# Opening of a fused attention and expert kernel: two key units taken chunk by chunk, joined small inputs, and a new order of loads and projections

## The edit

Four small inputs (identity, gate weight, expert bias, tie mask) become one array of 232 words a partition, and the positions, inverse frequencies and norm weights become another of 332; seven small loads become two. The loads are issued in another order. The first two key units are made together: for each of the four weight chunks, all products of that chunk for both tiles, with matmuls on constant data (FILLS) put between; the first value unit goes chunk by chunk too. The buffers of the split row tiles rotate otherwise. The lists of TensorE, ScalarE, VectorE and GpSimd are in a new order through the projection stage; the steps are the same ones.

```diff
+EARLY, LATE = KT + HALF + 2 * HD, P + DC * E + E + E * E
...
-SLOT = {i: (2 if i in (OWN, LAST) else i % 2 if i < OWN else (i - 1) % 2) for i in range(KT)}
+ROTATING = [i for i in range(1, KT) if i not in (OWN, LAST)]
+SLOT = {i: 1 + ROTATING.index(i) % 2 if i in ROTATING else 0 for i in range(KT)}
...
-    ("k", 0), ("k", 1), ("v", 0), ("v", 1), ("k", 2), ("k", 3), ("v", 2), ("v", 3), ("q", 0), ("v", 4), ("k", 4),
-    ("k", 5), ("v", 5), ("k", 6), ("k", 7), ("v", 6), ("q", 1), ("k", 8), ("v", 7), ("q", 2), ("v", 8), ("k", 9),
+    ("k", 0), ("k", 1), ("v", 0), ("k", 2), ("v", 1), ("k", 3), ("v", 2), ("v", 3), ("v", 4), ("q", 0), ("k", 4),
+    ("v", 5), ("k", 5), ("k", 6), ("k", 7), ("v", 6), ("q", 1), ("k", 8), ("v", 7), ("q", 2), ("v", 8), ("k", 9),
...
-WARM_UP = 9
+WARM_UP = 11
+FILLS = ((1, 3, 0), (2, 0, 2), (0, 0, 0), (3, 0, 0))
...
+        first = sb("first", [P, EARLY])
+        posi = first[:, 0:KT].bitcast(I32)
+        invf = first[:, KT:KT + HALF]
+        normw = first[:, KT + HALF:EARLY].rearrange("p (k d) -> p k d", k=2)
+        second = sb("second", [P, LATE])
+        idt = second[:, 0:P]
+        gatew = second[:, P:P + DC * E].rearrange("p (c e) -> p c e", c=DC)
+        ebias = second[:, P + DC * E:P + DC * E + E]
+        earlier = second[:, P + DC * E + E:LATE].rearrange("p (a b) -> p a b", a=E)
...
                 load_c(0)
-                for c in range(DC):
+                sp.dma_start(wraw[0][:, 0], wk[:, 0]).then_inc(wk_loaded[0], 16)
+                load_c(1)
+                for c in range(1, DC):
                     sp.dma_start(wraw[0][:, c], wk[:, c]).then_inc(wk_loaded[c], 16)
-                sp.dma_start(posi[:, :], pos).then_inc(const_loaded, 16)
-                sp.dma_start(invf[:, :], inv_freq).then_inc(const_loaded, 16)
-                load_c(1)
-                sp.dma_start(nw[:, :, 0, :], normw).then_inc(nw_loaded, 16)
+                load_c(2)
                 for c in range(DC):
                     sp.dma_start(wraw[1][:, c], wv[:, c]).then_inc(wv_loaded[c], 16)
+                    if c == 0:
+                        sp.dma_start(first[:, :], early).then_inc(first_loaded, 16)
+                load_c(3)
                 sp.dma_start(xres[:, :], x[:, 0]).then_inc(x_loaded[0], 16)
-                sp.dma_start(idt[:, :], ident).then_inc(idt_loaded, 16)
-                load_c(2)
+                sp.dma_start(second[:, :], late).then_inc(second_loaded, 16)
                 load_wq(0)
-                load_c(3)
                 sp.dma_start(xring[:, 1], x[:, 1]).then_inc(x_loaded[1], 16)
                 load_wq(1)
-                sp.dma_start(gatew[:, :, :], gate).then_inc(small_loaded, 16)
-                sp.dma_start(ebias[:, :], expert_bias).then_inc(small_loaded, 16)
-                sp.dma_start(earlier[:, :, :], before).then_inc(small_loaded, 16)
                 load_c(4)
...
-                    if kind == "q" or (kind, i) == ("v", 0):
-                        pe.wait_ge(w_high, DC * (2 if kind == "v" else 3 + i))
+                    if kind == "q":
+                        pe.wait_ge(w_high, DC * (3 + i))
...
-                        elif (kind, i) == ("v", 0):
-                            pe.wait_ge(wv_low[c % 2], c // 2 + 1)
...
                 def first_keys():
 
-                    ps, weights = bank("k", 0), wkv[:, 0]
-                    high, low = st[:, SLOT[0], 0], st[:, SLOT[0], 1]
-                    pe.wait_ge(st_high, 1)
+                    weights = wkv[:, 0]
                     for c in range(DC):
-                        pe.wait_ge(w_high, c + 1)
-                        pe.matmul(ps, high[:, c], weights[:, 0, c], start=(c == 0), stop=False)
+                        for i in range(2):
+                            idle(ps_p[-1], FILLS[c][i])
+                            pe.wait_ge(st_high, i + 1)
+                            pe.wait_ge(w_high, c + 1)
+                            pe.matmul(bank("k", i), st[:, SLOT[i], 0, c], weights[:, 0, c], start=(c == 0), stop=False)
+                            pe.wait_ge(st_low, i + 1)
+                            pe.matmul(bank("k", i), st[:, SLOT[i], 1, c], weights[:, 0, c], start=False, stop=False)
+                        idle(ps_p[-1], FILLS[c][2])
+                        pe.wait_ge(w_low, c + 1)
+                        for i in range(2):
+                            mm = pe.matmul(bank("k", i), st[:, SLOT[i], 0, c], weights[:, 1, c],
+                                           start=False, stop=(c == DC - 1))
+                            if c == DC - 1:
+                                mm.then_inc(unit_mm, 1)
+
+                def first_values():
+
+                    weights = wkv[:, 1]
                     pe.wait_ge(st_low, 1)
                     for c in range(DC):
-                        pe.matmul(ps, low[:, c], weights[:, 0, c], start=False, stop=False)
-                        pe.wait_ge(w_low, c + 1)
-                        mm = pe.matmul(ps, high[:, c], weights[:, 1, c], start=False, stop=(c == DC - 1))
-                    mm.then_inc(unit_mm, 1)
+                        pe.wait_ge(w_high, DC + c + 1)
+                        pe.matmul(bank("v", 0), st[:, SLOT[0], 0, c], weights[:, 0, c], start=(c == 0), stop=False)
+                        pe.matmul(bank("v", 0), st[:, SLOT[0], 1, c], weights[:, 0, c], start=False, stop=False)
+                        pe.wait_ge(wv_low[c % 2], c // 2 + 1)
+                        mm = pe.matmul(bank("v", 0), st[:, SLOT[0], 0, c], weights[:, 1, c],
+                                       start=False, stop=(c == DC - 1))
+                    mm.then_inc(v_mm, 1)
...
-                    (project, "k", 1), (project, "v", 0), (project, "v", 1), (turn_x, 0), (project, "k", 2),
-                    (project, "k", 3), (project, "v", 2), (turn_x, 1), (turn, "k", 0), (turn, "k", 1),
-                    (project, "v", 3), (project, "q", 0), (project, "v", 4), (project, "k", 4), (project, "k", 5),
...
+                    (first_values,), (project, "k", 2), (project, "v", 1), (turn_x, 0), (turn, "k", 0),
+                    (project, "k", 3), (project, "v", 2), (project, "v", 3), (turn, "k", 1), (project, "v", 4),
+                    (project, "q", 0), (project, "k", 4), (turn, "k", 2), (turn_x, 1), (project, "v", 5),
+                    (project, "k", 5), (turn, "k", 3), (project, "k", 6), (turn, "q", 0), (project, "k", 7),
+                    (project, "v", 6), (project, "q", 1), (maxima, 0, 0), (turn, "k", 4), (turn, "k", 5),
...
+                    (high, 0), (key_weights_high, 0), (key_weights_high, 1), (high, 1), (key_weights_high, 2),
+                    (high, 2), (key_weights_high, 3), (value_weights_high, 0), (value_weights_high, 1),
+                    (squares, "k", 0), (value_weights_high, 2), (value_weights_high, 3), (sines, 0),
+                    (squares, "k", 1), (normed, "k", 0), (query_weights_high, 0, 0), (value_high, 0),
+                    (squares, "k", 2), (query_weights_high, 0, 1), (normed, "k", 1), (high, 3),
+                    (query_weights_high, 0, 2), (high, 4), (query_weights_high, 0, 3), (value_high, 1),
+                    (normed, "k", 2), (squares, "k", 3), (high, 5), (sines, 1), (turned_high, "k", 0),
...
-                    (value_weights_low, 1), (value_weights_low, 3), (rms, "k", 0), (rsqrt, 0), (rms, "k", 1),
-                    (key_tables, 0), (direct, "k", 0), (query_weights_low, 0, 1), (key_tables, 1), (rsqrt, 1),
...
+                    (value_weights_low, 1), (rms, "k", 0), (value_weights_low, 3), (rsqrt, 0), (key_tables, 0),
+                    (rms, "k", 1), (direct, "k", 0), (key_tables, 1), (query_weights_low, 0, 1), (direct, "k", 1),
...
-                    (low, 0), (key_weights_low, 0), (key_weights_low, 1), (key_weights_low, 2),
-                    (key_weights_low, 3), (angles, 0, 0, 3), (low, 1), (angles, 0, 3, 4), (value_weights_low, 0),
-                    (angles, 0, 4, 6), (value_weights_low, 2), (angles, 0, 6, 7), (statistics, 0),
...
+                    (key_weights_low, 0), (low, 0), (low, 1), (key_weights_low, 1), (key_weights_low, 2),
+                    (key_weights_low, 3), (low, 2), (angles, 0, 0, 3), (value_weights_low, 0), (angles, 0, 3, 4),
+                    (angles, 0, 4, 6), (value_weights_low, 2), (angles, 0, 6, 7), (statistics, 0), (angles, 0, 7, 8),
```

More of the change, by code:

```diff
@@ L117, in used_count, with build @@
     return (KT - 1) * g + max(kt, 1)
-def build(nc, x, ctxt, pos, wk, wv, wq, wo, normw, inv_freq, ident, wexp, sw13, sw2, gate, expert_bias, before, out):
+def build(nc, x, ctxt, early, wk, wv, wq, wo, late, wexp, sw13, sw2, out):
     with ExitStack() as top:
@@ L142, in build @@
         xres = sb("xres", [P, D])
-        idt = sb("idt", [P, P])
+        first = sb("first", [P, EARLY])
[7 more added lines that the diff above has]
+        earlier = second[:, P + DC * E + E:LATE].rearrange("p (a b) -> p a b", a=E)
         ones = sb("ones", [P, P])
```

(108 more changed lines are left out.)

36 lines of the change are left out of this document (removed).

## The computation

```python
# x (2,512,512), ctx (2,1024,512); 16 query heads, 4 key/value heads of 128
h = layernorm(x)
q = rope(rms_norm(h @ Wq.T) * qw);  kv_in = concat([ctx, h])     # 1536 keys
k = rope(rms_norm(kv_in @ Wk.T) * kw);  v = kv_in @ Wv.T
x = x + softmax(q @ k.T / sqrt(128)) @ v @ Wo.T
y = layernorm(x)                                                 # FFN
s = sigmoid(y @ gate.T); top 2 of 8 experts by s + bias
x = x + shared_swiglu(y) + sum over the 2 experts of swiglu(y * s_e)   # hidden 352
```

## The kernel as it stood

| what | value |
|---|---|
| time, median of 3 (lowest to highest) | 256.21 us (254.38 to 280.75) |
| the profiled execution: its time, its span | 254.62 us, 252.8 us |
| busy share: TensorE, VectorE, ScalarE, GpSimd | 94%, 71%, 57%, 60% |
| chain that ended last | TensorE 67%, GpSimd 11%, VectorE 7%, DMA 7% |
| TensorE clock in the 40 slices | 0.9, 0.7, 0.7, then 0.9 or more to the end |

### One profiled run, no edit

How to read it: one execution, slowest core, us unless ns; L and a number is a source line. 1 busy time by engine, 2 the same in 40 slices (tenths; PEclk the granted TensorE clock), 3 DMA queues, 4 the chain that set the end, 5 groups by cost and what they waited for, 6 DMA issues and landing times.

```text
span 252.8 us, 3901 instructions; the slowest of 8 cores (247.5 to 252.8 us)
## 1 busy us (share of the span) xinstructions
PE 237.9 (94%) x1244; PEld 189.4 (75%) x1244; DVE 179.0 (71%) x285; ACT 143.8 (57%) x403; POOL 152.9 (60%) x162
## 2 busy tenths in 40 slices
PE   7399979997998999998999999999999999999995
PEld 4277868885886888886888876787777667688884
DVE  2369798866839785688677576997698766377743
ACT  4266946478774968737556644665457756444220
POOL 1048999967988899614876654579446965222000
PEclk9779999999999999999999999999999999999999
DMA  6899516006000000005999900407999899800001
GB/s 159 170 290 288 137 41 181 29 3 249 0 1 3 0 0 0 4 0 158 194 215 219 282 15 4 166 0 120 157 153 223 173 146 155 167 0 3 0 3 41
DMA packets 8451, 26.22 MB, mean 104 GB/s; under 512 B 1392, under 2 KB 2032, under 8 KB 6768
## 3 DMA queue, kind: packets, MB, share of 16 engines
q0 software_dynamic: 1152, 9.44, 23.3%
q1 hardware_dynamic: 7280, 16.54, 21.4%
HBM read 35.15 MB, written 0.26 MB: 140 GB/s over the span
## 4 chain that ended last, share of the span: by engine, by line
PE 67%; POOL 11%; DVE 7%; DMA 7%; issue 3%; ACT 2%; SPq 2%; DVEq 0%; POOLq 0%; ACTq 0%
PE banks L576 4%; PE banks L463 4%; PE banks L469 4%; PE banks L472 4%; PE banks L701 4%; PE banks L531 4%; DMA kv_plain<-in_wv 4%; PE banks L552 4%; PE banks L553 4%; PE banks L551 4%; PE banks L605 4%; PE banks L574 4%; PE banks L573 4%; PE banks L559 4%; POOL work_plain L966 3%
## 5 line engine op out<-in xcount | busy, mean ns | idle before, releaser
L1059 POOL TENSOR_TENSOR work<-work_plain,work 128x512 fp32r<-128x512 f32 x48 | 63.1, 1320 | 34.0 <-ACT work L910 28.5
L907 ACT ACTIVATE work_plain<-banks 128x512 f32<-128x512 f32 x48 | 28.9, 601 | 37.0 <-PE banks L559 34.4
L1189 DVE TENSOR_REDUCE mx<-banks 128x1 f32<-128x512 f32 (+1 forms) x48 | 31.7, 685 | 17.3 <-PE banks L531 17.3
L463 PE MATMUL banks<-work 128*128 128x512 f32 x108 | 30.4, 402 | 1.1 <-ACT work L782 1.1
L469 PE MATMUL banks<-work 128*128 128x512 f32 x108 | 29.5, 392 | 0.3 <-DVE work L1132 0.3
L472 PE MATMUL banks<-work 128*128 128x512 f32 x108 | 29.2, 390 | 0.0
L910 ACT ACTIVATE work<-banks 128x512 fp32r<-128x512 f32 x48 | 28.7, 598 | 0.0
L1002 POOL TENSOR_TENSOR work_plain<-work_plain 128x512 f32<-128x512 f32 x16 | 24.2, 1514 | 3.3 <-ACT work_plain L843 1.6
L843 ACT ACTIVATE work_plain<-banks,rr 128x128 f32<-128x128 f32 x64 | 18.4, 378 | 10.5 <-POOL rr L993 9.3
L1259 DVE TENSOR_TENSOR banks<-banks,work_plain 128x512 f32<-128x512 f32 x35 | 24.0, 687 | 0.3
L469 PEld LDWEIGHTS banks<-work 128*128 128x128 f32 x108 | 20.2, 188 | 5.1 <-DVE work L1132 0.7
(11 more groups left out here) (158 smaller groups left out, 528.5 us busy)
## 6 DMA issues: line engine op xcount, KB each, us to landing
kv<-in_wexp POOLq DMA_DIRECT2D x6, 1152.0 KB, 18.8
kv_plain<-in_wq SPq DMA_DIRECT2D x4, 1024.0 KB, 7.0
work_plain<-in_wo SPq DMA_DIRECT2D x4, 1024.0 KB, 10.4
work<-in_wexp POOLq DMA_DIRECT2D x2, 1152.0 KB, 23.7
q_plain<-in_ctxt SPq DMA_DIRECT2D x8, 256.0 KB, 3.7
work_plain<-in_sw SPq DMA_DIRECT2D x1, 1536.0 KB, 29.0
kv_plain<-in_wk SPq DMA_DIRECT2D x4, 256.0 KB, 5.8
kv_plain<-in_wv SPq DMA_DIRECT2D x4, 256.0 KB, 9.2
```

The lines of the kernel that those rows point to most:

```text
L463: pe.matmul(ps, high[:, c], weights[:, 0, c], start=(c == 0), stop=False)
L907: act.activation(p[:, s % RING], ps_s[s % RING], ACT.Exp, scale=SCALE).then_inc(p_done, 1)
L1059: pool.tensor_tensor(pl[:, s % RING], p[:, s % RING], ph[:, s % RING].bitcast(F32), ALU.subtract)\
L1189: dve.tensor_reduce(mx[:, g % 2, heads[0]:heads[1], c:c + 1].rearrange("p h a -> p (h a)"), ps_m[max_bank(j)][:, 0:count * n].rearrange("p ...
```

## Measured

The edit cost 0.68% of the run time.

| | before | after |
|---|---|---|
| median of all executions | 254.71 us | 257.17 us |
| ratio to before, 95% interval | | 1.0068 [1.0044, 1.0091] |
| span of the profiled execution, slowest core (lowest core) | 252.8 us (247.5) | 254.4 us (250.9) |
| first value weight issued, lowest and highest of the 8 cores | 5.1 and 5.6 us | 7.8 and 10.1 us |
| first value unit ended, median of the cores | 20.8 us | 22.3 us |

The lower part is read off the timelines of all cores. The kernel became slower by 0.7%. In 7 of 19 executions after and 2 of 19 before, some cores ran at a lower granted clock (0.89 in most) and the time was 270 us or more; these are in the medians, and every ratio here leaves them out.

A forecast was written before the change was run, and what follows sets the result against it. TensorE, nearly always busy from about 20 us, was taken to carry the opening's loss to the end: about 5 us lead, 2 given back, 1.5 won, about 4.5 off 254.6 to 255, so 250.5 us, range 246.5 to 254.5.

The forecast's parts named there:

- the loads: Opening: with small transfers out of the way, the value weights arrive near 14.3 us, where before they were there at 15.6.
- the lead of 5 us: First value unit: follows its weights by chunk and ends near 16.5 us instead of 21.7, a lead of about 5 us.
- The key weights about 1 us sooner: Opening loads: taking the small transfers out of that stretch brings the key weights about 1 us sooner.
- Both key units are worked off while the chunks arrive, at full clock: TensorE's opening: fills close the gaps between key products, so the granted clock no longer drops to 0.50; no separate gain given.
- The strongest way to no gain: VectorE and GpSimd bind through 50 us whatever TensorE does; under 1 us is left, time stays 254.5 us; no separate chance.
- The give-back and later gain: After the first value unit: 2 us given back around 32 to 36 us, 1.5 us won from gaps closed later.

## Review

### Why the prediction was wrong

The prediction was 250.5 us, about 1.7% faster; measured was 0.7% slower, ratio 1.0068 [1.0044, 1.0091].

- **The main cause is a wait in SyncE's list.** The changed kernel issues the third context load ahead of the value weights. That load refills a buffer and waits until VectorE has made the low part of the first row tile, and the new VectorE list puts this behind the first key weight chunk. The value weights therefore go out at 7.8 to 10.1 us on the eight cores, not at 5.1 to 5.6, and DMA moves 174 GB/s between 10 and 16 us (mean of the cores) where it moved 267. Exchanging only those two steps on VectorE brought the changed kernel from 1.0068 to 1.0014 [0.9971, 1.0056] of the time before; in the variant without filling matmuls the same exchange brought it from 1.0088 [1.0058, 1.0117] to 1.0013 [0.9982, 1.0045]. Putting only this load order and this VectorE order into the kernel before made that one slower, 1.0096 [1.0065, 1.0128]. The loss is not that of one late core alone: the span of the median core, over all executions compared, is 251.0 us before, 253.2 in the changed kernel and 251.2 with the exchange.
- **First step that failed: the loads.** The prediction put the value weights near 14.3 us. It took the loads in the order of issue as if nothing held them and left out the wait inside the load function, though the diff shows the call moved. In the changed kernel the first value weight chunk is split at 16.5 us on the slowest core, the core that the forecast was made from, and the last two at 18.2 and 18.8 us in the median. The Trainium skill, page "DMA: Bandwidth & Descriptors", section "Anatomy of one DMA — SWDGE (gpsimd) path", says that any semaphore wait of a DMA happens on the issuing sequencer before dispatch. The trace agrees for these loads, which SyncE issues: no issue between 3.5 and 9.7 us on that core, then 0 GB/s from 10 to 12 us.
- **Second step that failed: the lead of 5 us.** The prediction let the first value unit follow its weights chunk by chunk and end near 16.5 us. It ends at 22.3 us in the median of the changed kernel. The wait explains only part of this: with the two VectorE steps exchanged it still ended at 20.8 us, as in the kernel before, so there was no lead. The prediction left TensorE's own work out: the 24 products of the key units and the 11 fills occupy it until 16.3 us, and the twelve products of the value unit, 0.23 us apart, take 2.8 us more, which gives 19.1 us at the soonest. The other 1.7 us fit the lists: the last two value chunks had landed at 15.7 and 16.4 us but were split at 17.1 and 17.6, behind ScalarE's squares of the first key unit, and GpSimd had the low part of the last one ready at 20.2. In the changed kernel with these splits moved ahead of the squares the unit ended at 19.6 and 19.7 us on two cores where the last chunk had landed by 15.1 and 15.9 us. Both corrections together were not run.
- **"The key weights about 1 us sooner"** from fewer small transfers failed as well. With the joined arrays alone in the kernel before, the mean of the cores over the first 10 us was 172 GB/s for 170, the last key weight chunk was split at 10.2 us as before, and the time was 1.0047 [1.0013, 1.0082]. The Trainium skill, page "DMA: Bandwidth & Descriptors", section "Rules for kernel authors", advises to coalesce many small transfers into one large. Here the trace shows no gain from it, and the measurement decides.
- **"Both key units are worked off while the chunks arrive, at full clock"** held as to the clock: the mean granted clock from 10 to 16 us rose from 0.66 to 0.97. But the key units ended at 16.4 us in the median; the first key unit alone had been done by 15.1 us before. Without the fills they ended at 14.6 us, and the value unit came no sooner (23.0 us), while three of the eight cores fell to a granted clock of 0.51 to 0.75 between 10 and 16 us. With and without fills the time is the same within the intervals.
- **The strongest way to no gain,** that VectorE and GpSimd bind whatever TensorE does and the time stays, has the time nearly right once the wait is exchanged away (1.0014), but not for its reason, as there was no lead to lose. Where the value weights' splitting was put ahead of the first norms, one core had a lead of 3.0 us and gave it back, idle for 2.8 us between 24 and 32 us while it waited for VectorE; another had 2.3 us and still started scores 1.6 us sooner.
- **The give-back and later gain** (2 us lost, 1.5 won) was not tested as to the first part, as no lead came. From the end of the first value unit to the first scores matmul the cores took 92.4 us before and 91.8 us after in the median, 0.6 us won where 0.5 net was to be lost. TensorE's idle time at 32 to 36 us went from 1.0 us to nothing and at 60 to 80 us from 2.1 to 0.4, but 1.4 us is new at 80 to 105 us (means of the cores). From the first scores matmul to the end the slowest core takes 138.0 us in both (252.8 - 114.8, 254.4 - 116.4), so what the opening loses arrives at the end in full.

What stays open: why the joined loads alone cost about 0.5% in the kernel before, and how much of that the changed kernel carries; why the first key weight chunk is there only at 7.3 to 8.1 us on some cores, where most have it by 6.5; such a core was the slowest in the changed kernel's profile and in those of three of its variants; and what moving the value pieces alone does to the time, with two executions to go by.

### What to carry to other kernels

When loads are reordered, write beside each the semaphore that its issue waits for: one load that waits for a free buffer holds every load behind it in the same list, and the DMA engines run dry with work left to fetch, as here (0 GB/s for 2 us on the slowest core). Put waiting loads behind those that can go at once, or let the step that frees their buffer run first on its engine. Before forecasting when a work item ends, add up the work that its engine has ahead of it, and look in the other engines' lists for a step that its inputs stand behind. A work item that ends sooner is worth what the next shared engine can do with it, so follow the lead to the stage's end before counting it.

### What was not expected of the hardware

- Joining seven small loads (4 to 128 KB) into two changed neither the rate over the first 10 us (172 for 170 GB/s) nor the time for the better.
- Issuing the value weights 2.6 to 4.4 us sooner (core by core; 5.1 to 5.8 us for 7.8 to 10.1) brought the last of them into SBUF only 1.6 us sooner (16.4 us for 18.0, median), and the end of the first value unit 1.5 us forward.
- Without fills, a core whose TensorE was busy 0.69 us from 14 to 16 us and 0.26 us from 16 to 18 us was granted 0.50 at 18 to 20 us, and still 0.52 from 20 to 24 us with TensorE busy 3.92 of 4 us.
